# Second attention's keys and values made in the expert choice and ahead of the loop; six down weight buffers

## The edit

Keys of all 16 sequences and values of the first four are made in the expert choice of the first layer, in ten units of one bank each (*next_layer* on TensorE, *take_unit* on ScalarE), and kept in two new resident tiles, r.kT and r.V. The weights for that, wk1 and wv1, are loaded at the start. The values of the other twelve sequences are made in six units ahead of the second attention's loop (*next_values*, *take_values*), from context that *early.load* puts into w_raw behind the last expert. In the loop *queries_and_output* takes the place of the values, *keys_and_queries* is gone, and GpSimd copies the values of a sequence from r.V to vtok in the layout that weigh wants. VectorE's statistics of the third and fourth piece move into turns -2 and -1. The softmax weights P lie in the last eight experts' part of wgu, so those two loads of 1.5 MB move to the start of the second routing. Other tiles take the memory of r.kT and r.V later, and the down weights have six pairs of buffers (NDOWN) in place of three.

```diff
@@ expert choice, TensorE
             hidden(2)
+            pe.wait_ge(kv1_in, 32)
+            for u in range(2):
+                next_layer(u)
             turn_group(3)
             logits(2)
             hidden(3)
             logits(3)
+            for u in range(2, NKEYS):
+                next_layer(u)
+            pe.wait_ge(unit_sb, 2)
             pe.wait_ge(tops_sb, NH)
             nc.tensor.transpose(TURNED[0][:, 0:128], atf[:, :, :].rearrange("p h c -> p (h c)"), r.ident[:, :]
                                 ).then_inc(turned_ps, 1)
+            for u in range(NKEYS, UNITS):
+                next_layer(u)
@@ the units
+            def next_layer(u):
+                if u >= 6:
+                    pe.wait_ge(unit_sb, u - 3)
+                if u < NKEYS:
+                    g, half = u // 2, u % 2
+                    for k in range(KD):
+                        last = nc.tensor.matmul(unit_bank(u)[:, :].rearrange("p (b s) -> p b s", b=CG),
+                                                wk1[:, k, half * 128:(half + 1) * 128], cT[:, g * CG:(g + 1) * CG, k, :],
+                                                start=k == 0, stop=k == KD - 1)
...
@@ expert choice, ScalarE
+            sum_exps(0)
+            take_unit(2)
+            sum_exps(1)
+            for u in (3, 4, 5):
+                take_unit(u)
+            share_exps(0)
+            for u in (6, 7):
+                take_unit(u)
+            share_exps(1)
+            for u in range(NKEYS, UNITS):
+                take_unit(u)
@@ second attention, ScalarE ahead of the loop
-            for g, part in enumerate(GROUPS):
+            def root(g):
                 act.wait_ge(var_sb, g + 1)
-                nc.scalar.activation(whole(r.std, part), whole(r.var, part), ACT.Sqrt).then_inc(std_sb, 1)
+                nc.scalar.activation(whole(r.std, GROUPS[g]), whole(r.var, GROUPS[g]), ACT.Sqrt).then_inc(std_sb, 1)
...
+            for u in range(UNITS - 2):
+                take_values(u)
+            root(0)
+            for u in range(UNITS - 2, UNITS):
+                take_values(u)
+            for g in range(1, len(GROUPS)):
+                root(g)
@@ second attention, TensorE
+            pe.wait_ge(w_in, 16 * 2)
+            pe.wait_ge(c_in, 16 * 3)
+            for u in range(UNITS):
+                next_values(u)
             for t in TURNS:
...
                 if t >= -2:
-                    values_and_output(t)
+                    queries_and_output(t)
                 if now:
                     turn_p(t, 1)
                     weigh(t, 0)
                     turn_p(t, 2)
-                if ahead:
-                    keys_and_queries(t + 2)
-                if now:
                     weigh(t, 1)
@@ second attention, GpSimd, in its loop
                     normed(b + 2)
                     masked(b + 2)
+                    values(b + 2)
@@ second attention, VectorE
             first_stats(0, GROUPS[0])
+            invert_root(0, GROUPS[0])
             first_stats(1, GROUPS[1])
-            invert_root(0, GROUPS[0])
-            invert_root(1, GROUPS[1])
-            first_stats(2, GROUPS[2])
...
-                if t == -3:
+                if t == -2:
+                    invert_root(1, GROUPS[1])
+                    first_stats(2, GROUPS[2])
+                if t == -1:
+                    invert_root(2, GROUPS[2])
                     first_stats(3, GROUPS[3])
-                if t == -2:
-                    invert_root(2, GROUPS[2])
+                if t == 0:
                     invert_root(3, GROUPS[3])
@@ second routing, SP
             sp.dma_start(wr[:, :, :], a["L1_router_and_gate_w"].rearrange("(k p) n -> p k n", p=128)).then_inc(wr_in, 16)
+            for n in range(WGU_SOON // WGU_STEP, E1 // WGU_STEP):
+                load_gate_up(sp, a, wgu, wgu_in, n)
@@ second experts, SP
-            for t in range(NBUF):
+            for t in range(NDOWN):
                 load_down(t)
-            for t in range(PAIRS - NBUF):
+            for t in range(PAIRS - NDOWN):
                 sp.wait_ge(y_ps, t + 1)
-                load_down(t + NBUF)
+                load_down(t + NDOWN)
```

More of the change, by code:

```diff
@@ L120, in attention0_phase, with unit_bank @@
     CG = 4
+    NKEYS = 2 * (B // CG)
+    UNITS = NKEYS + EARLY_V // 2
+    UNIT_BANKS = (r.banks[0], r.banks[1], r.banks[2], r.banks[3], r.banks[6], r.banks[5])
+    def unit_bank(u):
+        return UNIT_BANKS[u if u < 2 else 2 + (u - 2) % 4]
     def pt_bank(t, use):
@@ L448, in logits @@
                     last.then_inc(l_ps, 1)
+            def next_layer(u):
[7 more added lines that the diff above has]
+                                                start=k == 0, stop=k == KD - 1)
+                else:
+                    for n in range(2):
+                        for k in range(KD):
+                            last = nc.tensor.matmul(unit_bank(u)[:, n * D:(n + 1) * D], cT[:, 2 * (u - NKEYS) + n, k, :],
+                                                    wv1[:, k, :], start=k == 0, stop=k == KD - 1)
+                last.then_inc(unit_ps, 1)
             pe.wait_ge(zeroed, 10)
@@ L543, in silu, with take_unit @@
                 nc.scalar.activation(hid[:, g * NB * S:(g + 1) * NB * S], HID[g % 2][:, :], ACT.Silu).then_inc(h_sb, 1)
+            def take_unit(u):
+                act.wait_ge(unit_ps, u + 1)
+                if u < NKEYS:
+                    g, half = u // 2, u % 2
+                    nc.scalar.copy(r.kT[:, half, g * CG:(g + 1) * CG, :].rearrange("p b s -> p (b s)"), unit_bank(u)[:, :]
+                                   ).then_inc(unit_sb, 1)
+                else:
+                    if u == NKEYS:
+                        act.wait_ge(xn_stored, 32)
+                    n = 2 * (u - NKEYS)
+                    nc.scalar.copy(r.V[:, n:n + 2, :].rearrange("p b d -> p (b d)"), unit_bank(u)[:, :]).then_inc(unit_sb, 1)
             act.wait_ge(g_in, 32)
@@ L567, in _, with sum_exps @@
             silu(2)
+            take_unit(0)
             take_group(3)
             silu(3)
-            for h in range(NH):
+            take_unit(1)
+            def sum_exps(h):
                 act.wait_ge(top_sb, h + 1)
@@ L874, in attention1_phase @@
         turned = [sb(f"turned{n}", [128, 2, KD, S]) for n in range(2)]
-        kT = [sb(f"kT{n}", [128, 2, S]) for n in range(2)]
         qz = [sb(f"qz{n}", [128, 2, 2, S]) for n in range(2)]
@@ L878, in attention1_phase @@
         negmax = [sb(f"negmax{n}", [128, NJ, NG]) for n in range(2)]
-        P = [sb(f"P{n}", [128, NJ, NG, S]) for n in range(2)]
+        late = wgu[:, WGU_SOON:, :].rearrange("p e n -> p (e n)")
+        P = [late[:, n * NJ * NG * S:(n + 1) * NJ * NG * S].rearrange("p (j g s) -> p j g s", j=NJ, g=NG) for n in range(2)]
         pT = [sb(f"pT{n}", [128, NG, S]) for n in range(2)]
@@ L938, in _ @@
             masked(1)
+            pool.wait_ge(ones_made, 6)
+            values(0)
+            values(1)
             pool.wait_ge(bias_sb, 1)
@@ L945, in _, with next_values @@
                     masked(b + 2)
+                    values(b + 2)
         @block.tensor
         def _(pe):
+            def next_values(u):
+                for n in range(2):
+                    b = 2 * u + n
+                    for k in range(KD):
+                        first = (b % 4 * KD + k) * S
+                        last = nc.tensor.matmul(r.banks[u][:, n * D:(n + 1) * D], w_raw[b // 4][:, first:first + S], wv[:, k, :],
+                                                start=k == 0, stop=k == KD - 1)
+                last.then_inc(unit_ps, 1)
             def turn_rows(t):
-                if t >= B - 2:
-                    pe.wait_ge(y_sb, t - 1)
-                elif t >= -2:
-                    pe.wait_ge(q_sb, t + 3)
                 rows = []
@@ L1188, in _ @@
                     largest(t + 1, 2)
-                if ahead:
-                    take_values(t + 2)
+                if ahead and t >= -2:
+                    take_queries(t + 2)
                 if out:
@@ L1198, in _ @@
                     measure(t - 2)
-                if ahead:
-                    take_keys(t + 2)
-                    take_queries(t + 2)
-                if out:
                     gather_stats(t - 2)
@@ L1265, in _ @@
                 load_expert(sp, a, w_raw, raw_in, e + 1)
-            early.load(sp, a)
+            sp.wait_ge(w_sb, E0 * 3)
+            early.load(sp, a, w_raw)
             sp.wait_ge(added[0], E0 * 64)
@@ L1846, in _, with experts1_phase @@
             added(3)
-def experts1_phase(nc, r, a, early, w_raw, spare, w4, tile_expert, tile_rows, tile_dest, xn_dram, ys_dram, wgu, wgu_in, xt, x_in, out):
-    NBUF = 3
+def experts1_phase(nc, r, a, pair, w_raw, spare, w4, tile_expert, tile_rows, tile_dest, xn_dram, ys_dram, wgu, wgu_in, xt, x_in, out):
+    NBUF, NDOWN = 3, 6
     NXT = len(x_in)
@@ L1865, in experts1_phase @@
```

(13 more changed lines are left out.)

147 lines of the change are left out of this document (77 added, 70 removed).

## What the kernel has to compute

```python
x = x + tanh(g_xattn[0]) * L0_xattn(layernorm(x), ctx, ctx, ...)        # attention0
x = x + tanh(g_ffn[0])   * L0_ffn(layernorm(x), ...)                    # expert choice, experts0
x = x + tanh(g_xattn[1]) * L1_xattn(layernorm(x), ctx, ctx, mask, ...)  # attention1
x = x + tanh(g_ffn[1])   * L1_ffn(layernorm(x), ...)                    # routing1, experts1

def _L1_xattn_ref(query, key, value, mask, w_q, w_k, w_v, w_o, b_o):
    Q = split_heads(query @ w_q.T)       # 16 heads of 16
    K = split_heads(key @ w_k.T)
    V = split_heads(value @ w_v.T)
    scores = jnp.einsum('bhqd,bhkd->bhqk', Q, K) / jnp.sqrt(...)
    scores = jnp.where(mask[:, None, :, :] == 0, -1000000000.0, scores)
    attn = jax.nn.softmax(scores, axis=-1)
    out = jnp.einsum('bhqk,bhkd->bhqd', attn, V)
    return out... @ w_o.T + b_o
```

## Baseline

| | us |
|---|---|
| median of 3 runs | 1363.02 |
| lowest and highest | 1362.11, 1373.45 |
| the profiled execution | 1364.06 |
| span of its trace | 1362.3 |
| mean granted clock of TensorE, share of full | 0.972 |
| TensorE busy | 1260.1 (92%) |
| VectorE, ScalarE, GpSimd busy | 756.1, 675.0, 696.7 |
| the second attention, from its first instructions to the next stage | 772.4 to 974.9 |

### One profiled run, no edit

How to read it: one execution, slowest core, us unless ns; L and a number is a source line. 1 busy time by engine, 2 the same in 40 slices (tenths; PEclk the granted TensorE clock), 3 DMA queues, 4 the chain that set the end, 5 groups by cost and what they waited for, 6 DMA issues and landing times. The chain is left out here.

```text
span 1362.3 us, 25868 instructions
## 1 busy us (share of the span) xinstructions
PE 1260.1 (92%) x9066; PEld 953.3 (70%) x9066; DVE 756.1 (56%) x1606; ACT 675.0 (50%) x1511; POOL 696.7 (51%) x701
## 2 busy tenths in 40 slices
PE   4999838999999999999999679999799999999996
PEld 3777627888888888888888657777556645555444
DVE  6788764444444444444444346666485355555554
ACT  3777834545545445454454336656331155555552
POOL 6555213666666666666664433221038547776760
PEclk9999978999999999999999879999799999999998
DMA  6344422444444444444463355300100057777768
GB/s 232 56 63 64 93 100 95 109 108 109 108 108 108 108 108 105 106 105 104 105 164 49 67 195 191 113 18 2 64 1 1 24 171 224 224 224 220 223 182 308
DMA packets 145878, 161.97 MB, mean 119 GB/s; under 512 B 79333, under 2 KB 106603, under 8 KB 144496
## 3 DMA queue, kind: packets, MB, share of 16 engines
q1 hardware_dynamic: 111504, 106.50, 26.0%
q0 software_dynamic: 32256, 52.46, 18.6%
q10 hardware_dynamic: 2016, 1.71, 0.4%
HBM read 122.86 MB, written 39.85 MB: 119 GB/s over the span
## 5 line engine op out<-in xcount | busy, mean ns | idle before, releaser
L1282 POOL DMA_INDIRECT x_dram<-e_y,rows x128 | 218.2, 1705 | 191.8 <-ACT e_y L1390 167.1
L1317 PE MATMUL bank<-e_xg_hi,e_w_hi 128*128 128x512 f32 x512 | 159.1, 392 | 3.5 <-issue 2.0
L1425 DVE TENSOR_TENSOR e_hid<-e_sg,bank 128x512 f32<-128x512 f32 x128 | 88.0, 687 | 129.9 <-PE bank L1317 94.8
L1378 ACT CAST e_hidden_hi<-e_hid 128x512 fp32r<-128x512 f32 x128 | 79.5, 621 | 160.5 <-DVE e_hid L1425 160.5
L1221 POOL DMA_INDIRECT spare<-xn_dram,rows x128 | 125.1, 977 | 66.1 <-issue 38.4
L1317 PE MATMUL bank<-e_xg_hi,e_w_lo 128*128 128x512 f32 x512 | 158.2, 390 | 0.0
L1317 PE MATMUL bank<-e_xg_lo,e_w_hi 128*128 128x512 f32 x512 | 158.2, 390 | 0.0
L1428 DVE TENSOR_TENSOR e_hidden_lo<-e_hid,e_hidden_hi 128x512 fp32r<-128x512 f32 x128 | 88.6, 692 | 87.9 <-ACT e_hidden_hi L1378 87.9
L1953 PE MATMUL bank<-w,e_xT 128*64 128x384 f32 x320 | 116.5, 485 | 1.7 <-DVE e_wt L2055 1.7
L1953 PE MATMUL bank<-e_wt,e_xT 128*64 128x384 f32 x320 | 116.6, 486 | 0.0
L1390 ACT ACTIVATE e_y<-bank,shares 128x256 f32<-128x256 f32 x128 | 60.8, 475 | 106.5 <-PE bank L1330 106.1
(11 more groups left out here) (332 smaller groups left out, 2775.1 us busy)
## 6 DMA issues: line engine op xcount, KB each, us to landing
w<-in_L_ffn_w SPq DMA_DIRECT2D x48, 512.0 KB, 5.1
wgu<-in_L_gate_up SPq DMA_DIRECT2D x8, 1536.0 KB, 7.5
e_wd<-in_L_down SPq DMA_DIRECT2D x52, 192.0 KB
e_picked<-ys_dram SPq DMA_DIRECT2D x6, 1024.0 KB, 9.7
b_wq<-in_L_down SPq DMA_DIRECT2D x27, 192.0 KB
b_wk<-in_L_down SPq DMA_DIRECT2D x27, 192.0 KB
b_wv<-in_L_down SPq DMA_DIRECT2D x27, 192.0 KB
b_wo<-in_L_down SPq DMA_DIRECT2D x27, 192.0 KB
```

Source lines behind the costliest of these rows:

```text
L1282: nc.gpsimd.indirect_dma_start(out=x_dram[:, :], out_offset=bass.IndirectOffsetOnAxis(ap=rows[:, e, q:q + 1], axis=0), in_=y[q][:, :], in_ ...
L1317: last = nc.tensor.matmul(bank[f % 2][:, :], w[:, k * F0 + f * 128:k * F0 + (f + 1) * 128], x[:, k, h * SLOTS:(h + 1) * SLOTS], start=(w, ...
L1378: nc.scalar.copy(hidden[0][:, f, :], hid[f % 2][:, :]).then_inc(hi_sb, 1)
L1425: nc.vector.tensor_tensor(hid[f % 2][:, :], sg[f % 2][:, :], U_BANK[f % 2][:, :], ALU.mult).then_inc(hid_sb, 1)
```

## Forecast, written ahead of the run

TensorE bounds the second attention's loop (140.88 of 141.60 us) but waits ahead of it and in the expert choice. -9.0 - 2.3 - 1.3 - 0.5 = -13.1 gives 1350.0 us on the median's scale; 8-in-10 range 1342 to 1358.

## Timing with the edit

Change in run time: -0.68%.

The changed kernel takes 1357.81 us (median of 20 executions, 1350.33 to 1363.44), the kernel before 1363.53 (20 executions, 1358.28 to 1373.45). The ratio, which is not the quotient of the two medians, is 0.9932, with a 95% interval of 0.9911 to 0.9954: 6 to 12 us faster, 9.3 in the middle; the medians alone lie 5.7 us apart.

The account below looks back on a forecast made before the run.

Parts of the forecast that it names:

- rival D: Second attention's loop: gain lost to another engine, circle grows to 9.9 or more; 1355 to 1359 us; chance 0.19.
- the circle: Second attention's loop: chain of waits through ScalarE, TensorE and VectorE, 9.48 us, that no turn can beat.
- the first three terms: Predicted savings in the second attention's loop (-9.0 us), its start (-2.3) and the expert choice (-1.3).
- The loop, -9.0: Second attention's loop: turns fall from 10.22 to 9.48 us, twelve turns, taken as -9.0 us.
- rival B: Second attention's loop: TensorE's clock falls, turns of 13.5 to 16.9 us, slower than before; chance 0.05.
- The start, -2.3: Start of second attention: exponentials wait for ScalarE's fourth root, which follows VectorE; -2.3 us, -3.1 at full clock.
- rival A: Start of second attention: fourth root does not hold the exponentials; start -10 instead of -2.3, 1342 us; chance 0.08.
- The choice, -1.3: First layer's expert choice: key units fill TensorE's holes and keep its clock; -1.3 us, best -1.6, worst +1.5.
- rival C: Expert choice: key units run at half clock and push the search's transposes, 10 us late; 1361 us; chance 0.06.
- 0.3 past 178.67: Expert choice: first two key units end at 179.0, 0.3 us past the last rows' turn at 178.67.
- The six buffers, -0.5: Last stage: six down weight buffers remove a wait for down weights; -0.5 us, between 0 and -1.
- At nothing: Moved gate and up loads, context load and early weight loads cost nothing; a failed cover costs 2 to 5 us once.

Follow-up runs that it names:

- e4: Changed kernel with the four mask products of the scores of t+2 ahead of the last weighing of turn t; ratio 0.9873 to the kernel before.
- e8: Kernel before the change with only the four mask products moved ahead of the last weighing; ratio 1.0003.
- e2: Changed kernel with VectorE's statistics of the third and fourth group each one turn earlier; 1348.24 us, ratio 0.9885.
- e1: Changed kernel run again with no edit; 1353.23 us, ratio 0.9912 to the kernel before.
- e3: Changed kernel without the two value units of the expert choice, so values of the first four sequences are not made; ratio 0.9913.
- e5: Changed kernel with three pairs of down weight buffers instead of six; ratio 0.9937.
- e6: Changed kernel with the first two key units of the expert choice behind the last logits instead of ahead of the last rows' turn; ratio 0.9953.
- e10: Kernel before the change, no edit, another trace; 1368.73 us, one execution.
- e7: Changed kernel with earlier statistics and masks cut in two, half ahead of the third weighing, half behind the rows' turn; 1334.94 us, ratio 0.9773.

## Review

### Why the prediction was right

**The number.** That the median lies within the range is in part luck. It is 0.2 us below the upper end, above the forecast's own 1345.5 to 1354.5, and nine of the twenty executions are above 1358 themselves. It also lies in rival D's 1355 to 1359, but D's mechanism was not there: the circle did not grow. (D's sum is written with 12 x 0.3; a circle of 9.9 instead of 9.48 gives 12 x 0.42 = 5.0, which is its 1355.) What was right is the mechanism of the first three terms, and the sizes below.

**The loop, -9.0.** Measured -8.86 in the twelve turns that were long before (122.60 to 113.74). The circle of five rows gave 9.48, and each of the twelve lasted 9.47 to 9.48. e4 shows that it is a circle, by taking a step out; e8 shows that it was not the bound before. The queries behind the first turned weights cost nothing, nor did GpSimd's copies (rival D), and the clock stayed at 1.00 with TensorE at 91% (rival B). The rule on the clock in the Trainium skill (TensorE: Matmul & The Clock Gate, Part 1), by which gaps can bring the slow clock back, did not come into play in the loop, whose gaps are of 0.5 us. Ahead of the second scores the trace agrees with it: over the pause of 5.29 us the granted clock is 0.53 in the mean, and the scores behind it take 2.09 us, against 1.17 in the loop. The long pause is not needed, though: in e2 the clock fell there too, behind waits of 2.02 us and less.

**The start, -2.3.** The step held: the exponentials wait for the fourth root, and that for VectorE. The exponentials start 25.3 us behind the end of the experts where it was 28.6, so 3.3 earlier, beside the 3.1 worked out for full clock. Size: from the end of the experts to the third scores 40.5 to 41.6 us in five traces with the change's own start (e1, e3, e5, e6 and the first), and 42.2 to 44.0 in three of the kernel before: -1.9 by the means (40.9 and 42.9), and -3.4 between the two first traces. e2 shows what the hold costs: 4.5 us of the 7.7 that rival A set between a start with it and one without.

**The choice, -1.3.** The mechanism was right (e6), the size was not always there; the key units did not run at half clock (rival C), and the transpose of the indices came 21.3 us behind the third first matrix, where the prediction had 194.9 - 173.65 = 21.25. Counted from the start of GpSimd's last addition of the first attention's output to the first expert's product, the kernel before and its variant need 34.0 to 34.1 us in three traces of four and 32.7 in one (e10) in which the clock did not fall, 1.00 from 178 to 184; the changed kernel needs 32.1 to 32.3 in three traces and 33.5 to 34.1 in three. In the latter TensorE came later to the third matrix (0.4 us ahead of the addition to 0.2 behind it, 1.4 to 1.5 ahead in the others), and the two units, 3.4 us long, ran past the time at which the rows were there: the turn of the last rows started at 180.25 in e2, 4.7 us behind the addition, against 3.5 before. By the means of four and six traces it is -0.7. The step that was mis-sized is "0.3 past 178.67", which was taken from one trace.

**The six buffers, -0.5.** Not there: with three pairs the wait was 0.2 us in e5 and 0.3 to 0.5 in the three traces of the kernel before, and the stage as long. The row of 2.61 us that it was read from was one wait at one late tile.

**At nothing.** The two gate and up loads and the context came in time: neither the value units nor the routing has a wait for them in the trace after. The stall in the first expert (in two traces the first layer's experts last 568.9 and 566.8 us, in the six others of the changed kernel and its variants 563.3 to 563.7) was in no term, and whether the change has part in it is open.

The terms as measured, -8.9 - 1.9 - 0.7 = -11.5, lie inside the interval of the ratio (-6.3 to -12.1 us) near its end; e1's ratio of 0.9912 is -12.0. What is missing to the forecast of -13.1 is the start (0.4), the choice (0.6) and the buffers (0.5); the 2.2 us between -11.5 and the middle of the interval are assigned to nothing; the half clock and the stall each move single executions by more.

### What to carry to other kernels

When work leaves the engine that fills a loop, price the gain by the next circle of waits, not by the work that leaves: here 1.76 us of products a turn were worth 0.74, and the circle could be read before the change from a turn that lacked those products. Then look at the circle for a step that need not stand in it; an edit that is worth nothing in a full loop (e8, 0.1 us a turn) can be worth as much as the change itself once there is room (e4, 0.7). And where a list of instructions gets work put ahead of a loop, check what else on that engine's list waits for a late producer: three lines of VectorE's order cost 4.5 us here.

### What the runs showed of the hardware

TensorE's clock can stay at half (1.2 of 2.4 GHz) for more than 20 us while TensorE has no pause: at 0.52 over 20.00 us of work in 20.00 (e1), at 0.50 over another (e10), behind a pause of 5.7 us as in all the other traces, after which it was there back at 1.00 within some four us (first trace after: 0.51 from 970 to 974, 1.00 from then on). Whether the clock stays or comes back, TensorE's work behind the pause is the same transposes and products of 33 columns; where the clock stayed at half, it rose once the products of 512 columns had begun (e1: they begin at 981.58, and the clock is 1.00 from 985 on). It came in four of twelve traces (e1, e3, e7, e10), in both kernels. From the routing's first transpose to the first gate and up product these four take 127.3 to 128.0 us, the eight others 118.0 to 118.6: some 9 us, the largest difference between executions that the traces show. From the sixteenth scores on it is 6.7 us in e1 and 8.1 in e10, because the end of the attention, too, ran at half clock in the first traces of either kernel, for some 7 us (before: 0.52 from 957 to 964; after: 0.51 from 950 to 957), for less long in e10 and not at all in e1 (1.00 from 930 to 957).
